# Two products by the rows' low parts, each on 64 of the array's 128 rows

## The edit

The product by the high parts (`xrest[0]`) stays on 128 rows, by the weights' high and low parts at once. The product by the low parts (`xrest[1]`) now uses 64 rows, by the weights' high part alone: partitions 0 to 63 for an even tile of inner units, 64 to 127 for an odd one. The two stand next to each other, after the even tile's other four products and before the odd tile's. So that the odd tiles' high parts stand on partitions 64 to 127, the split of the weights in the first stage, once for each expert, is one subtraction for the even tiles and one for the odd ones. The product of the low parts by the weights' low part is no longer made. The wait for the odd tile's bank comes ahead of the two half products.

```diff
     def low_rest(self, dve, e):
         dve.wait_ge(self.rest_hi, e + 1)
-        lower = self.rest[64:128, e * F:(e + 1) * F]
-        dve.tensor_tensor(lower, self.raw[64:128, :], lower.bitcast(F32), ALU.subtract).then_inc(self.rest_lo, 1)
+        for odd in range(2):
+            half = slice(64, 128) if odd == 0 else slice(0, 64)
+            mine = self.by_tile(self.rest[half, e * F:(e + 1) * F], odd)
+            ins = dve.tensor_tensor(mine, self.by_tile(self.raw[half, :], odd), mine.bitcast(F32), ALU.subtract)
+        ins.then_inc(self.rest_lo, 1)
+
+    def by_tile(self, cols, odd):
+
+        return cols.rearrange("p (t o c) -> p t o c", o=2, c=128)[:, :, odd, :]
...
+        def whole_tile(b, f, start, stop):
+            cols = slice(f * 128, (f + 1) * 128)
+            terms = [(wmain[a][:, b % 2, cols], xmain[c]) for a, c in PASSES] + [(wrest[:, b % 2, cols], xrest[0])]
+            for n, (ww, xx) in enumerate(terms):
+                ins = pe.matmul(ps_h[:, f % 3, 0:TB], ww, xx[:], start=(start and n == 0), stop=(stop and n == len(terms) - 1))
+            return ins
+
+        def half_tile(b, f, start, stop):
+            high = slice(64 * (f % 2), 64 * (f % 2) + 64)
+            return pe.matmul(ps_h[:, f % 3, 0:TB], wrest[high, b % 2, f * 128:(f + 1) * 128], xrest[1][high, :],
+                             start=start, stop=stop)
+
...
-            for f in range(FT):
+            for f in range(0, FT, 2):
                 wait(pe, h_lo, FT * b + f - 2)
-                cols = slice(f * 128, (f + 1) * 128)
-                rest = wrest[:, b % 2, cols]
-                terms = [(wmain[a][:, b % 2, cols], xmain[c]) for a, c in PASSES] + [(rest, part) for part in xrest]
-                for n, (ww, xx) in enumerate(terms):
-                    ins = pe.matmul(ps_h[:, f % 3, 0:TB], ww, xx[:], start=(n == 0), stop=(n == len(terms) - 1))
-                ins.then_inc(h_mm, 1)
+                whole_tile(b, f, True, False)
+                wait(pe, h_lo, FT * b + f - 1)
+                half_tile(b, f, False, True).then_inc(h_mm, 1)
+                half_tile(b, f + 1, True, False)
+                whole_tile(b, f + 1, False, True).then_inc(h_mm, 1)
```

## The computation

```python
# D = 192 features, F = 768 inner units, 8 experts, two experts for each token
h = jax.nn.relu(jnp.einsum('egcd,edf->egcf', expert_in, wi))
expert_out = jnp.einsum('egcf,efd->egcd', h, wo)
out = jnp.einsum('gsec,egcd->gsd', combine, expert_out)
```

## Where the time went without the edit

| what | value |
|---|---|
| median of 3 runs | 1549.26 us (1547.3 to 1549.73) |
| profiled execution | 1546.81 us, span 1545.1 us |
| TensorE products (PE) | 1454.5 us busy, 94% |
| weight loads (PEld) | 1409.9 us, 91% |
| VectorE (DVE) | 1103.2 us, 71% |
| ScalarE (ACT) | 964.2 us, 62% |
| GpSimd (POOL) | 1136.9 us, 74% |

### Profiler output for the unedited kernel

How to read it: one execution, slowest core, us unless ns; L and a number is a source line. 1 busy time by engine, 2 the same in 40 slices (tenths; PEclk the granted TensorE clock), 3 DMA queues, 4 the chain that set the end, 5 groups by cost and what they waited for, 6 DMA issues and landing times.

```text
span 1545.1 us, 30889 instructions
## 1 busy us (share of the span) xinstructions
PE 1454.5 (94%) x9278; PEld 1409.9 (91%) x9278; DVE 1103.2 (71%) x3112; ACT 964.2 (62%) x2133; POOL 1136.9 (74%) x907
## 2 busy tenths in 40 slices
PE   5899999899991699999999999999999999999996
PEld 4799889799981699999999999999999999999996
DVE  3589999788887466666667676767676767676764
ACT  1578888678871356565656565656566666666663
POOL 2127777677776488878878888878888878887885
PEclk8899999999995799999999999999999999999999
DMA  1356777344533244444444454544444444445453
GB/s 41 117 144 127 151 143 131 79 93 92 97 77 67 70 106 93 106 93 106 93 106 93 106 95 105 95 105 95 105 93 106 95 103 96 105 94 105 94 105 49
DMA packets 171976, 153.64 MB, mean 99 GB/s; under 512 B 56499, under 2 KB 148530, under 8 KB 171811
## 3 DMA queue, kind: packets, MB, share of 16 engines
q0 software_dynamic: 60160, 63.58, 25.9%
q1 hardware_dynamic: 111394, 88.06, 22.0%
q10 hardware_dynamic: 256, 0.02, 0.0%
HBM read 56.90 MB, written 58.49 MB: 75 GB/s over the span
## 4 chain that ended last, share of the span: by engine, by line
PE 66%; issue 0%; DMA 0%; POOL 0%; SPq 0%; DVE 0%; ACT 0%; POOLq 0%
PE ps_hid L1424 31%; PE ps_y L1435 21%; PE ps_y L1437 9%; PE ps_xT L1409 4%; POOL out L1323 0%; DMA xrow<-normalized_tokens,tab 0%; DMA tab<-slot_table 0%; SPq L1292 0%; SPq L1289 0%; DVE xmain_lo L1367 0%; SPq L1297 0%; ACT xmain_hi L1332 0%; DVE xrest_lo L1368 0%; SPq L1287 0%; DVE yrow L1396 0%
## 5 line engine op out<-in xcount | busy, mean ns | idle before, releaser
L1323 POOL DMA_INDIRECT out<-yrow,tab x276 | 438.2, 1588 | 125.1 <-issue 107.1
L1435 PE MATMUL ps_y<-wout,hid_hi 128*128 128x384 f32 x1656 | 483.4, 362 | 0.0
L1311 POOL DMA_INDIRECT xrow<-normalized_tokens,tab x276 | 384.6, 1393 | 96.6 <-issue 72.0
L1388 DVE SCALAR_TENSOR_TENSOR hid_lo<-ps_hid,hid_hi 128x384 fp32r<-128x384 f32 x552 | 307.9, 558 | 198.1 <-ACT hid_hi L1353 198.1
L1437 PE MATMUL ps_y<-wout,hid_lo 128*128 128x192 f32 x1656 | 414.6, 250 | 0.0
L1353 ACT ACTIVATE hid_hi<-ps_hid 128x384 fp32r<-128x384 f32 x552 | 271.7, 492 | 222.2 <-PE ps_hid L1424 222.2
L1437 PEld LDWEIGHTS ps_y<-wout,hid_lo 128*128 128x128 f32 x1656 | 316.4, 191 | 0.0
L1435 PEld LDWEIGHTS ps_y<-wout,hid_hi 128*128 128x128 f32 x1656 | 311.0, 188 | 0.0
L1036 POOL DMA_INDIRECT slot_table<-entry,idx x224 | 224.2, 1001 | 68.1 <-issue 65.6
L1361 ACT ACTIVATE yrow<-ps_y,tab 128x192 f32<-128x192 f32 x276 | 116.5, 422 | 160.3 <-PE ps_y L1437 159.0
L1424 PE MATMUL ps_hid<-xmain_hi,wmain_hi 128*128 128x384 f32 x552 | 187.9, 340 | 2.1 <-DVE xrest_lo L1368 2.1
(11 more groups left out here) (285 smaller groups left out, 2674.0 us busy)
## 6 DMA issues: line engine op xcount, KB each, us to landing
wrest<-wi_rest_all SPq DMA_DIRECT2D x92, 384.0 KB, 3.0
out<-h SPq DMA_DIRECT2D x64, 192.0 KB, 4.7
normalized_tokens<-xn SPq DMA_DIRECT2D x64, 192.0 KB
p<-in_x SPq DMA_DIRECT2D x127, 64.0 KB
wo_all<-in_L_ffn_wo SPq DMA_DIRECT2D x8, 576.0 KB
xrow<-normalized_tokens,tab POOLq DMA_INDIRECT x276, 3.3
out<-yrow,tab POOLq DMA_INDIRECT x276
normalized_tokens<-xn SPq DMA_DIRECT2D x64, 64.0 KB
```

The lines of the kernel that those rows point to most:

```text
L1311: pool.indirect_dma_start(xrow[:, b % 3, j, :], None, xs_dram, bass.IndirectOffsetOnAxis(ap=tab[:, b % 4, j, 0:1].bitcast(I32), axis=0), b ...
L1323: pool.indirect_dma_start(out, bass.IndirectOffsetOnAxis(ap=tab[:, b % 4, j, 0:1].bitcast(I32), axis=0), yrow[:, b % 2, j, :], None, bound ...
L1388: dve.scalar_tensor_tensor(hid[1][:, f, :], ps_h[:, f % 3, 0:TB], 0.0, hid[0][:, f, :].bitcast(F32), ALU.max, ALU.subtract).then_inc(h_lo, 1)
L1435: pe.matmul(ps_y[:, j, 0:2 * D], slots_f[0], wout[:, b % 2, f, :, :].rearrange("p h d -> p (h d)"), start=(f == 0), stop=False)
```

## Forecast, written ahead of the run

TensorE's time per block was taken to bound the expert stage; saved slots of 48 us would give 1501 us, but GpSimd's spare time was to limit the gain to 13 us, giving 1536 us, range 1505 to 1590.

## Measured

Run time went up by 4.0%.

The changed kernel takes 1609.64 us (median of 4 runs, 1609.13 to 1611.99) against 1549.03 us for the kernel before in the same measurement: ratio 1.0396, 95% interval 1.0378 to 1.0414. That is 60.6 us more, or 0.220 us for each of the 276 pairs of tiles (92 blocks, three pairs). The profiled execution's span is 1607.4 us, against 1545.1 us.

A forecast was written before the change was run, and what follows sets the result against it.

The forecast's parts named there:

- What TensorE works at sets the time: Expert stage: TensorE has no gap, busy 500.00 of 500 us, so its time per block is what acts.
- Two products on the two halves stream side by side, ten slots become nine: Hidden products, each pair of tiles: two 64-row products share one slot, saving 0.175 us a pair, 0.525 us per block.
- forecast gain of 48 us: Expert stage: the saved slots, 0.525 us per block over 92 blocks, which alone would give 1501 us.
- A change of the row count costs nothing, or at most 0.16 us: Hidden products, twice a pair: nothing in the forecast time; up to 0.16 us each in the rival that ends at 1589 us.
- each change empties the array: Rival, hidden products: drains at row-count changes add 40 us, giving 1589 us; chance about 0.4 of costing more than gained.
- GpSimd would hold the gain back: Expert stage: GpSimd, with about 0.14 us spare per block, sets a 10.87 us loop, limiting the gain to 13 us.
- The divided split of the weights costs little: First stage: splitting the weights' low part in two adds little, eight times; no time was given.

## Afterwards

### Why the prediction was wrong

**Main cause.** Each time TensorE goes from products on 128 rows to products on 64 rows, or back, it loses about 0.2 us, more than the 0.175 us slot that a product takes. A pair of tiles has two such changes and saves one slot. The measured loss of 60.6 us is 0.220 us for each of the 276 pairs; with the saved slot of 0.175 us added, that is 0.395 us for two changes, 0.197 us each. Runs with other numbers of changes show the same price: with the same order, the same wait and the low products on all 128 rows (no change) the kernel took 1552.54 us beside 1551.07 for the kernel before; with the two 64-row products apart, so ten slots and four changes a pair, 1770.66 us, 0.199 us a change; with both on the same half of the array, so ten slots and two changes, 1666.66 us, 0.209 us a change.

**What TensorE works at sets the time.** Right. In the expert stage it is recorded as busy throughout in both traces at a granted clock of 1.00, and the loss per block (5.93 us of hidden products instead of 5.25 on the chain that ended last, 0.68 us) times 92 blocks, 63 us, is the loss of the program.

**Two products on the two halves stream side by side, ten slots become nine.** Right as a mechanism. In the changed kernel 552 products of 439 ns have 121.9 us of busy time, half of their sum; with both on the same half of the array the kernel took 1666.66 us, about 55 us above the changed one, or 0.199 us, about a slot, for each pair. The forecast gain of 48 us is there and is more than paid away. The Trainium skill, "TensorEngine Tiling (Array Packing)", Key Properties, says that tiles can load and multiply in parallel; the traces agree: two such products together are recorded with 0.44 us, and one alone, in the kernel that keeps them apart, with 0.44.

**A change of the row count costs nothing, or at most 0.16 us.** This step failed. The forecast of 1536 us put a change at nothing; that each change empties the array stood beside it only as a rival, at a chance of 0.4, with up to 0.16 us a change and 1589 us as the worst. A change cost about 0.197 us. Two changes at 0.16 us would already have outweighed the slot of 0.175 us: the sign was lost by leaving the cost out of the forecast, and the worst case was too low because the price was too small.

The 0.16 us was the recorded length of a product less its pitch. It left out that the weights of the next product are not loaded ahead across the change. In the changed kernel's timeline the first load of the other row count starts only 0.27 us after the last product did, and the product behind it seems to stream only once its load is in, about 0.11 us later: so far apart two loads stand there (1002.90 and 1003.01), and by so much the recorded product is longer (0.44 for 0.33 us). So an estimate of the parts of a change: 0.09 us (0.27 less the slot of 0.175) until the load may start, and 0.11 us of a load with nothing streaming beside it. By this estimate emptying the array costs less than the 0.16 us, and the load that was left out more than makes up for it. Inside one row count that load costs nothing: with the 64-row products issued twice the four loads were done in 0.30 us and the added pair cost 0.187 us, hardly more than a slot. The division is read from records whose ends are modelled, and no run separated its two parts, so it is not shown; their sum is measured.

The Trainium skill, "TensorEngine Tiling (Array Packing)", Key Properties, says that a change of the tiling mode drains TensorE. The trace agrees as far as it goes: no load runs for 0.25 us ahead of the 64-row ones.

**GpSimd would hold the gain back.** Never reached. It was taken to have 0.14 us to spare in a block, a gap of 0.44 us ahead of the first scatter less the usual 0.30; that this gap holds a wait fits the traces, as the scatter starts 0.83 us after VectorE's gated sum ended both there and in the changed kernel, where it waits 1.80 us. Whether GpSimd would have bound a faster TensorE at 10.87 us a block was not tried. That loop is no fixed length: a block's three gathers took 4.28 us before and 3.59 us in the changed kernel.

**The divided split of the weights costs little.** Right: TensorE's busy time in the attention stage's stretch is 358.81 us, 358.87 before, and the kernel with that split and 128 rows took 1552.54 us beside 1551.07 for the kernel before.

### What to carry to other kernels

Before some products of a stream are put on part of the array's rows, count the changes of the row count, not the products: here, with products of 384 columns, each cost about 0.197 us, and a visit (there and back) 0.395 us, so a visit would have to save at least three slots of 0.175 us to gain anything, by estimate three pairs side by side in place of six products; no run tried that. The weight loads, hidden elsewhere in the expert stage, show at such a border, so the price to set against the gain is, by the estimate above, the tail of the last product and the load of the next one together. A busy share of 100% doesn't show any of this; the number of products in a stretch and the idle times ahead of the weight loads do.

### What the runs showed that was not expected

- A 64-row product costs as much by itself as two on the two halves: 0.37 us on the chain between 128-row products in both cases, and 0.18 us (0.55 - 0.37) for each further pair in the same visit.
- GpSimd's gathers change length: 1.41, 1.87 and 1.00 us in a block before, 1.09, 1.06 and 1.44 us in the changed kernel; the scatters kept 1.55 to 1.63 us. The longest start while VectorE makes the low part of the output weights (1.36 us), and are longer by about what is left of that: before, 1.87 us with 0.95 us left; in the changed kernel, 1.44 us with 0.56 us left. That the one causes the other is read from the traces alone; no run changed this work by itself.
